# Query, key and value products of an attention: 192 channels contracted as 128 + 64 instead of 96 + 96

**Profiler page.** One profiled execution on the slowest core, in us unless ns is written; L12 is line 12 of the kernel. 1 busy time (PEld: TensorE's weight loads), 2 busy tenths in 40 slices (PEclk: granted clock), 3 DMA queues, 4 the chain that ended last, 5 costly groups with the idle time before them and its releaser, 6 DMA issues. The chain is left out here.

```text
span 7217.2 us, 105307 instructions
## 1 busy us (share of the span) xinstructions
PE 5756.3 (80%) x35534; PEld 4223.5 (59%) x35596; DVE 3583.9 (50%) x8303; ACT 2706.7 (38%) x5733; POOL 1573.1 (22%) x1856
## 2 busy tenths in 40 slices
PE   6676666899999999988888888987988924999029
PEld 3444444577777777677676776776777812465013
DVE  5777776655555555532232232223454424988343
ACT  3443343355555555533242342300000025887103
POOL 0005652842000000021101101102222202655001
PEclk8776667899999999989999999967999967999569
DMA  3333462355444430088778778746787765554879
GB/s 89 91 93 82 136 175 57 101 164 153 114 115 115 115 88 28 24 223 254 225 217 255 220 220 260 220 146 171 209 230 210 207 179 189 137 131 130 244 209 321
DMA packets 1034680, 1181.54 MB, mean 164 GB/s; under 512 B 245777, under 2 KB 872088, under 8 KB 1011098
## 3 DMA queue, kind: packets, MB, share of 16 engines
q1 hardware_dynamic: 757552, 921.20, 43.6%
q0 software_dynamic: 69984, 173.33, 8.0%
q10 hardware_dynamic: 206858, 83.18, 5.1%
HBM read 733.16 MB, written 504.50 MB: 171 GB/s over the span
## 5 line engine op out<-in xcount | busy, mean ns | idle before, releaser
L1704 DVE TENSOR_TENSOR f_g<-f_g,f_h 128x2048 f32<-128x2048 f32 x98 | 224.6, 2292 | 860.6 <-ACT f_g L1647 860.6
L1903 PE MATMUL j_p<-j_w,j_s 128*128 128x192 f32 x3072 | 567.9, 337 | 100.0 <-DMA j_std<-summed_pixels 100.0
L1903 PEld LDWEIGHTS j_p<-j_w,j_s 128*128 128x128 f32 x3072 | 525.0, 197 | 125.7 <-DMA j_std<-summed_pixels 102.9
L1260 DVE TENSOR_REDUCE a_mxs<-a_pS 128x4 f32<-128x1024 f32 x256 | 313.4, 1224 | 522.3 <-PE a_pS L1099 522.3
L1417 POOL DMA_DIRECT2D f_side<-f_h x392 | 230.4, 595 | 1554.2 <-ACT f_h L1639 751.8
L1194 ACT ACTIVATE a_eT<-a_pT 128x512 f32<-128x512 f32 x512 | 305.2, 596 | 695.0 <-PE a_pT L1108 695.0
L1596 PE MATMUL f_pB<-f_h,f_TB 32*128 32x240 f32 x1568 | 458.3, 414 | 127.1 <-DMA f_side<-f_h 54.1
L1647 ACT ACTIVATE f_g<-f_pB 128x2048 f32<-128x2048 f32 x98 | 183.9, 1877 | 846.3 <-DMA summed_pixels<-f_g 511.9
L1186 ACT ACTIVATE a_e<-a_pS,a_nmx 128x256 f32<-128x256 f32 x1024 | 473.9, 474 | 31.5 <-DVE a_nmx L1261 18.6
L1600 PE MATMUL f_pB<-f_side,f_TB 25*128 25x256 f32 x1568 | 482.8, 430 | 0.0
L1598 PE MATMUL f_pB<-f_side,f_TB 24*128 24x256 f32 x1568 | 482.8, 430 | 0.0
(11 more groups left out here) (293 smaller groups left out, 12550.6 us busy)
## 6 DMA issues: line engine op xcount, KB each, us to landing
summed_pixels<-f_g SPq DMA_DIRECT2D x98, 1024.0 KB, 12.1
j_s<-summed_pixels SPq DMA_DIRECT2D x128, 768.0 KB
tile_weights<-taps_flat SPq DMA_DIRECT2D x128, 392.0 KB
f_xn<-xhat_tiles SPq DMA_DIRECT2D x98, 512.0 KB, 4.0
f_TA<-tile_weights SPq DMA_DIRECT2D x98, 512.0 KB, 10.4
f_TB<-ring_weights SPq DMA_DIRECT2D x98, 512.0 KB, 12.0
f_g<-xhat_tiles SPq DMA_DIRECT2D x96, 512.0 KB, 4.0
ring_weights<-taps_flat SPq DMA_DIRECT2D x112, 392.0 KB
```

The lines of the kernel that those rows point to most:

```text
L1903: nc.tensor.matmul(dst, s[:, n % 2, px, c, b * P:(b + 1) * P], w2[:, c, :], start=(c == 0), stop=False)
```

**Old kernel.**

| | before |
|---|---|
| time, median of 3 runs | 7201.33 us |
| profiled execution: its time / its span | 7218.84 us / 7217.2 us |
| TensorE matmuls (PE) busy | 5756.3 us (80%) |
| VectorE (DVE) busy | 3583.9 us (50%) |
| ScalarE (ACT) busy | 2706.7 us (38%) |
| queries and keys, matmuls, first and last start | 1218.4 and 3043.5 us |
| queries and keys, matmuls, busy | 481.1 us in 2048 records |

**Reference program.**

```python
b, c, h, w = 2, 192, 128, 128            # n = 16384 tokens in each image
xn = _ln(xs, g1, b1)                     # over the 192 channels
qkv = xn @ wqkv_w + wqkv_b               # 192 -> 3 * 192
shuf = jnp.take_along_axis(qkv, sort_idx[:, :, None], axis=1)
y = shuf.reshape(b, n // 256, 256, 3, HEADS, hd)        # HEADS = 4, hd = 48
y = jnp.transpose(y, (3, 0, 1, 4, 2, 5))
q2, k2, v2 = (y[0], y[1], y[2])
attn = jnp.einsum('bghqd,bghkd->bghqk', q2, k2) * hd ** (-0.5)
attn = jax.nn.softmax(attn, axis=-1)
o = jnp.einsum('bghqk,bghkd->bghqd', attn, v2)
...
x_aca = o @ proj_w + proj_b
```

**Change tried.** The 192 channels are contracted as 128 + 64. The first 128 of queries and keys take four matmuls over the whole array. The remaining 64 lie twice in `xT`, on partitions 0 to 63 and again on 64 to 127: their weights for the queries lie in the lower row half and those for the keys in the upper (`few_qk`), and the four matmuls alternate between the two halves and write to two different PSUM banks. To have the 64 channels twice, each group's rows are loaded with 256 columns instead of 192, by a second DMA, and turned as 2 x 128 columns instead of 2 x 96. The values contract 128 + 64 too, one behind the other. The constants come by 19 DMAs instead of 14.

```diff
-        xs = sb("xs", [P, 2, QT, C])
-        xT = sb("xT", [KC, 2, GS])
+        xs = sb("xs", [P, 2, QT, 2 * P])
+        xT = sb("xT", [P, 2, GS])
...
-                    for k in range(2):
-                        for w in range(2):
-                            con_in(wqk[:, k, 2 * w:2 * w + 2, :].rearrange("p m (u e) -> p (m u) e", u=2)[:, :, 0:HD],
-                                   wqkv[k * KC:(k + 1) * KC, w * C:(w + 1) * C].rearrange("p (h e) -> p h e", h=HEADS))
+                    for w in range(2):
+                        con_in(wqk[:, 2 * w:2 * w + 2, :].rearrange("p m (u e) -> p (m u) e", u=2)[:, :, 0:HD],
+                               wqkv[0:P, w * C:(w + 1) * C].rearrange("p (h e) -> p h e", h=HEADS))
+                        con_in(few_qk[w * FEW:(w + 1) * FEW, :, :].rearrange("p m (u e) -> p (m u) e", u=2)[:, :, 0:HD],
+                               wqkv[P:C, w * C:(w + 1) * C].rearrange("p (h e) -> p h e", h=HEADS))
...
                 def load(g, half):
                     sp.wait_ge(s_X, g + 1)
-                    sp.dma_start(xs[:, half, :, :], xs_v[bass.ds(g, 1)]
+                    sp.dma_start(xs[:, half, :, 0:C], xs_v[bass.ds(g, 1)]
+                                 .rearrange("a p t c -> (a p) t c")).then_inc(xs_in[half], 16)
+                    sp.dma_start(xs[:, half, :, C:2 * P], xs_v[bass.ds(g, 1), :, :, P:C]
                                  .rearrange("a p t c -> (a p) t c")).then_inc(xs_in[half], 16)
 
...
                 def rows_turned(gg, half, f):
-                    te.wait_ge(xs_in[half], gg * 16 + 16)
+                    te.wait_ge(xs_in[half], gg * 32 + 32)
                     te.wait_ge(s_xc, f + 1)
                     for t in range(QT):
-                        for k in range(2):
-                            mm = nc.tensor.transpose(pX[:, k, t * P:(t + 1) * P], xs[:, half, t, k * KC:(k + 1) * KC],
-                                                     ident[:, :])
+                        px = slice(t * P, (t + 1) * P)
+                        nc.tensor.transpose(pX[:, 0, px], xs[:, half, t, 0:P], ident[:, :])
+                        mm = nc.tensor.transpose(pX[:, 1, px], xs[:, half, t, P:2 * P], ident[:, :])
                     mm.then_inc(s_X, 1)
 
                 def queries_keys(f):
                     te.wait_ge(s_xc, f + 2)
                     te.wait_ge(s_qk, f + 1)
                     for m in range(4):
-                        for k in range(2):
-                            mm = nc.tensor.matmul(pQK[:, m, :], wqkg[:, k, m, :], xT[:, k, :], start=(k == 0),
-                                                  stop=(k == 1))
+                        nc.tensor.matmul(pQK[:, m, :], wqkg[:, m, :], xT[:, 0, :], start=(m % 2 == 0), stop=False)
+                    for i in range(2):
+                        for w in range(2):
+                            few = slice(w * FEW, (w + 1) * FEW)
+                            mm = nc.tensor.matmul(pQK[:, 2 * w + i, :], few_qkg[few, i, :], xT[few, 1, :], start=False,
+                                                  stop=(i == 1))
                     mm.then_inc(s_QK, 1)
 
                 def values(f, first=False):
                     if not first:
                         te.wait_ge(s_y, f)
                     for t in range(QT):
-                        for k in range(2):
-                            mm = nc.tensor.matmul(mV[:, t, :], xT[:, k, t * P:(t + 1) * P], wvg[:, k, :],
-                                                  start=(k == 0), stop=(k == 1))
+                        px = slice(t * P, (t + 1) * P)
+                        nc.tensor.matmul(mV[:, t, :], xT[:, 0, px], wvg[:, 0, :], start=True, stop=False)
+                        mm = nc.tensor.matmul(mV[:, t, :], xT[0:FEW, 1, px], wvg[0:FEW, 1, :], start=False, stop=True)
```

More of the change, by code:

```diff
@@ L771, in phase_attend @@
         ones = sb("ones", [1, P])
[L772 to L779, removed]
+        FEW = C - P
+        g1 = sb("g1", [P, 2])
+        b1 = sb("b1", [P, 2])
+        b1w = sb("b1w", [P, 2, P])
+        wqk = sb("wqk", [P, 4, P])
+        wqkg = sb("wqkg", [P, 4, P])
+        few_qk = sb("few_qk", [P, 2, P])
+        few_qkg = sb("few_qkg", [P, 2, P])
+        wv = sb("wv", [P, 2, C])
+        wvg = sb("wvg", [P, 2, C])
         wp = sb("wp", [P, 2, C])
@@ L798, in phase_attend @@
         y = sb("y", [P, QT, C])
-        pX = ps("pX", [KC, 2, GS])
+        pX = ps("pX", [P, 2, GS])
         pQK = ps("pQK", [P, 4, GS])
@@ L875, in _ @@
                 wqkv, wb = a["L0_conv_wqkv_w"], a["L0_conv_wqkv_b"]
-                sp.wait_ge(cleared, 3)
+                sp.wait_ge(cleared, 4)
                 with nc.allow_non_contiguous_dma("small constants"):
-                    for k in range(2):
-                        for w in range(2):
-                            con_in(wqk[:, k, 2 * w:2 * w + 2, :].rearrange("p m (u e) -> p (m u) e", u=2)[:, :, 0:HD],
-                                   wqkv[k * KC:(k + 1) * KC, w * C:(w + 1) * C].rearrange("p (h e) -> p h e", h=HEADS))
+                    for w in range(2):
[3 more added lines that the diff above has]
+                               wqkv[P:C, w * C:(w + 1) * C].rearrange("p (h e) -> p h e", h=HEADS))
                     for u in range(2):
@@ L884, in _ @@
                                wb[0:2 * C].rearrange("(m u e) -> u e m", u=2, e=HD)[u])
-                    con_in(wv[:, :, :], wqkv[:, 2 * C:3 * C].rearrange("(k p) n -> p k n", k=2))
+                    con_in(wv[:, 0, :], wqkv[0:P, 2 * C:3 * C])
+                    con_in(wv[0:FEW, 1, :], wqkv[P:C, 2 * C:3 * C])
                     for u in range(2):
@@ L888, in _ @@
                                a["L0_conv_proj_w"].rearrange("(p u e) n -> u e p n", u=2, e=HD)[u])
-                    con_in(g1[:, :], a["L0_conv_g1"].rearrange("(k p) -> p k", k=2))
-                    con_in(b1[:, :], a["L0_conv_b1"].rearrange("(k p) -> p k", k=2))
+                    for t, v in ((g1, a["L0_conv_g1"]), (b1, a["L0_conv_b1"])):
+                        con_in(t[:, 0:1], v[0:P].rearrange("(p o) -> p o", o=1))
+                        for w in range(2):
+                            con_in(t[w * FEW:(w + 1) * FEW, 1:2], v[P:C].rearrange("(p o) -> p o", o=1))
                     con_in(brow[:, 0:C], wb[2 * C:3 * C].rearrange("(a n) -> a n", a=1))
@@ L1053, in _ @@
                 te.wait_ge(made, 3)
-                te.wait_ge(con, 16 * 14)
+                te.wait_ge(con, 16 * 19)
                 te.wait_ge(pre_dv, 1)
                 for m in range(4):
-                    for k in range(2):
-                        nc.tensor.matmul(pQK[:, 0, m:m + 1], wqk[:, k, m, :], b1[:, k:k + 1], start=(k == 0),
-                                         stop=(k == 1)).then_inc(pre_pe, 1)
-                for k in range(2):
-                    nc.tensor.matmul(pO[:, 0, 0:C], b1w[:, k, :], wv[:, k, :], start=(k == 0), stop=False)
+                    few = slice(m // 2 * FEW, (m // 2 + 1) * FEW)
+                    nc.tensor.matmul(pQK[:, m, 0:1], wqk[:, m, :], b1[:, 0:1], start=True, stop=False).then_inc(pre_pe, 1)
+                    nc.tensor.matmul(pQK[:, m, 0:1], few_qk[few, m % 2, :], b1[few, 1:2], start=False,
+                                     stop=True).then_inc(pre_pe, 1)
+                nc.tensor.matmul(pO[:, 0, 0:C], b1w[:, 0, :], wv[:, 0, :], start=True, stop=False)
+                nc.tensor.matmul(pO[:, 0, 0:C], b1w[0:FEW, 1, :], wv[0:FEW, 1, :], start=False, stop=False)
                 nc.tensor.matmul(pO[:, 0, 0:C], ones[:, :], brow[:, 0:C], start=False, stop=True).then_inc(pre_pe, 1)
@@ L1229, in _ @@
                 ve.sem_inc(s_V, 1)
-                nc.vector.memset(wqk[:, :, :, :], 0.0).then_inc(cleared, 1)
+                nc.vector.memset(wqk[:, :, :], 0.0).then_inc(cleared, 1)
+                nc.vector.memset(few_qk[:, :, :], 0.0).then_inc(cleared, 1)
                 nc.vector.memset(bqk0[:, :], 0.0).then_inc(cleared, 1)
                 nc.vector.memset(wp[:, :, :], 0.0).then_inc(cleared, 1)
[L1233 to L1237, removed]
+                ve.wait_ge(con, 16 * 19)
+                nc.vector.tensor_copy(b1w[:, :, :], b1[:, :].unsqueeze(2).to_broadcast([P, 2, P])).then_inc(pre_dv, 1)
+                nc.vector.tensor_scalar(wqkg[:, :, :], wqk[:, :, :], g1[:, 0:1], None, ALU.mult)
+                nc.vector.tensor_scalar(few_qkg[:, :, :], few_qk[:, :, :], g1[:, 1:2], None, ALU.mult)
+                nc.vector.tensor_scalar(wvg[:, 0, :], wv[:, 0, :], g1[:, 0:1], None, ALU.mult)
+                nc.vector.tensor_scalar(wvg[0:FEW, 1, :], wv[0:FEW, 1, :], g1[0:FEW, 1:2], None, ALU.mult)
                 ve.wait_ge(pre_pe, 10)
-                nc.vector.tensor_tensor(bqk[:, :], pQK[:, 0, 0:4], bqk0[:, :], ALU.add)
+                nc.vector.tensor_tensor(bqk[:, :], pQK[:, :, 0], bqk0[:, :], ALU.add)
                 link(nc.vector.tensor_copy(bv[:, :], pO[:, 0, 0:C]))
```

**Estimate beforehand.** TensorE was taken to set the pace in the attention stage. Saving 0.76 us in each of 128 turns gives 97 us, against 6 us of added costs: 7110 us predicted, range 7080 to 7170.

**After the run.** The kernel needs nearly the same time, 0.4% less.

The changed kernel takes 7183.46 us (median of 13 runs, 7164.31 to 7200.15), the kernel before 7210.53 us over as many runs beside it (7196.51 to 7232.9). The ratio is 0.996 with an interval of 0.9948 to 0.9972: 27 us, 0.4% faster. The forecast was 7110 us.

The account below looks back on a forecast made before the run.

Parts of the forecast that it names:

- 0.76 us less a turn: Attention, queries and keys: four whole products plus four in paired row halves take 2.89 us instead of 3.65.
- lump of 6 us: Whole kernel: five more constant loads, two more clears, wider transposes and values' 64-row second half together cost 6 us.
- The rival: Queries, keys and values: alternating whole and half-row products loses 0.1 us a turn, about 7220 us; chance of slower 0.05.
- the right sum: Queries and keys: 1.83 us for four whole products plus 1.06 us for the pairs, 2.89 us.
- The slack: Second scores: ScalarE's last PSUM read ends at 1726.69, shortened products at 1726.99, leaving 0.30 us.
- The transfers and the start: Attention loads: one more transfer of the repeated 64 channels causes no wait; dearer start counted within 6 us.

**Why the prediction was wrong.**

**The main cause: the values got 0.58 us slower in each turn, through changes of form inside them.** By form I mean how much of the array a product uses: its whole height (96 or 128 rows), a row half (48 or 64 rows) or a column half. I forecast 0.76 us less a turn of 256 rows and 7110 us; the turn became 0.27 us shorter, and the kernel took 7183.46 us beside 7210.53 (ratio 0.996, 0.9948 to 0.9972). With the values' second product contracted over all 128 rows, the upper 64 weights zero, and nothing else altered, the values went back from 2.08 to 1.50 us, the turn to 13.15 us and the kernel to 7117.12 us beside 7216.29 (ratio 0.9856), 99 us under the kernel before.

**The step that failed.** The prediction put "values whose second half contracts only 64 rows but streams as many columns" into a lump of 6 us for the whole kernel. The number of columns was the wrong thing to count. The second product now uses half the rows of the array, so the values go whole, half, whole, half, and then come outputs in column halves. That is three changes of form more than before, at 0.19 us each: 0.58 us a turn, 74 us over 128 turns, where the lump for everything had 6. Ordering the same four matmuls whole, whole, half, half took two of the three away, and with them 0.38 us a turn (ratio to before 0.9899). Two changes more in the queries and keys, again with the same matmuls, cost 0.40 us a turn and turned the gain into a loss (1.0025). The Trainium skill, in "TensorEngine Tiling (Array Packing)", under Key Properties, says that changing the tiling mode, and not just the tile, drains TensorE. The traces agree: weights that are otherwise loaded 0.16 us ahead of their matmul start together with it, after 0.23 us of idle load path, and a change costs 0.19 to 0.20 us here.

**The rival had the mechanism, at too high a price.** The prediction's strongest way to a slower kernel was that alternating costs more than the pairing gives, "both in the queries and keys and in the values": 0.1 us lost a turn in place of 0.76 gained, so 0.86 us. The price measured is 0.58 us, all of it in the values; it took three quarters of the gain and not all of it. The rows of the kernel before had a hint: the scores, eight records in row halves, took 1.06 us to the next product, although four steps of two overlapping records make only 0.87 at the 0.217 us a record that the run with one row half shows. The remaining 0.19 us is the price of changing the form, part of it ahead of the scores and part behind: with half-height products ahead of them the scores take 0.97.

**The queries and keys: the right sum, by two errors that cancelled.** Forecast 2.89 us, measured 2.89. The four whole products took 1.92 us and not 1.83: the prediction halved all of the 3.65 us, but about 0.19 us of that is the change of form, which stays when half the matmuls go (8 x 0.217 + 0.19 = 1.92). The pairs took 0.97 us and not 1.06: the prediction gave them the time of the scores, with both sides of a change in it, but the scores behind the pairs already have their form. The 0.09 us by which these scores became shorter was not forecast at all. The overlap is what saves: with all four half-height matmuls in the lower row half the turn grew by 0.87 to 14.59 us, and the kernel to 7284.76 us, 1.0% over the one before.

**The slack was right.** The second scores reuse a PSUM tile that ScalarE must have read. Its read ends 0.30 us ahead of them, as worked out, and no new wait came up in the turn. With the values whole, the turn kept the full 0.76 + 0.09 us: 13.99 - 0.85 = 13.14, against 13.15 measured.

**The transfers and the start were right.** The prediction expected no wait for the second load of rows. That load lands in 3.2 us, and no matmul of the turn waits for it; the four transposes take 0.60 us from the first start to the last end, with 128 columns as with 96. The start of the first queries and keys, with five constants more ahead of it, lies at 1218.8 us instead of 1218.4. The change has one more clear, and not two as the prediction counted; that moves nothing.

**From the turn to the kernel.** 0.27 us x 128 turns is 35 us, and the attention stage became 27.9 us shorter. In the first 20 turns nothing was gained: the queries and keys of the 21st begin at 1542.1 us before and at 1542.4 after. The remaining 108 turns at 0.27 us make 29 us. This is the windows view for 1300 to 1400 us, in that first part, TensorE alone (length, busy time and records, granted clock, DMA share, GB/s), before and then after:

```profile
1300.00:1400.00 100.00, 79.37 (x421) 0.85 0.35 112
```

```profile
1300.00:1400.00 100.00, 83.71 (x403) 0.74 0.36 116
```

The granted clock stood at 0.85 in the one and at 0.74 in the other, between its levels of 1.2 and 2.4 GHz, and fewer records went through (403 against 421). That goes with the missing gain in these two traces. The other five profiles have 0.76 to 0.84 in this stretch, with one profile a kernel, so the lower clock isn't shown to be an effect of the change.

**What to carry to other kernels.**

Half-height matmuls pay when two of them run in the two row halves, and each change between whole and half height, in either direction, has a price of its own; count these changes along the order of the program as you count columns. Here the price was 0.19 to 0.20 us, nearly the 0.217 us of a record of 256 columns. Where a short remainder of the contraction has no partner in the other half, fill it with zeros to whole height (the values then took the 1.50 us that they took as 96 + 96), or put all remainders together next to work that already has their form.

**What the runs showed that I had not expected.**

The order of the half-height matmuls didn't matter. With both of the lower half first and then both of the upper, two records still began within the first 0.03 us and two more within the next 0.33 us, and all eight took 0.97 us; with every one in the lower half they began one at a time. The Trainium skill, in "TensorE: Matmul & The Clock Gate", Part 3: Packing small matmuls — row/col tiling, says that matmuls start and end in the order of the program. The traces differ from that rule in two places. In the order lower, lower, upper, upper, four records of the lower half come first; at 0.217 us each, the first upper record could begin only with the last of them, after 0.65 us, and the four upper ones would need 0.87 us from there, 1.52 us in all and not 0.97. And with every half-height product of the queries and keys in the lower half, a record of the scores, which stand behind all of them in the program, began at 2215.19 us and the last record of the keys at 2215.40. Half of the scores lie in the upper half, which was free; that the early record is one of these is my inference, as the profile doesn't name the half. How far ahead a record can get, no run here shows.
